# Routing tile by tile inside the attention loop of a token embedder, attention and expert kernel

## The chip, the cores and the metric

The kernel runs on one core of a Trainium2 chip. The metric is the device time of one execution in microseconds (us). Before the change it is 2218.14 us, the median of three runs (2217.45 to 2220.81). One more execution was recorded by the profiler; the rows below come from that one.

The core has five engines with queues of their own, worked off in order: PE (TensorE, matmuls; its weight loads are shown as PEld), DVE (VectorE), ACT (ScalarE), POOL (GpSimd) and SP (SyncE, which issues transfers). They meet through semaphores: an instruction adds to one when it is done, and another queue waits until it has reached a value.

## The reference

64 examples give 25 image tokens and 32 text tokens each, so 57 tokens of width 192. Attention and a mixture of experts follow:

```python
h = concatenate([image_tokens(x), text_tokens(x_txt)], axis=1)      # 64 x 57 x 192
h = h + attention(layernorm(h))                                     # 8 heads of width 192
h = h + experts(layernorm(h))

# experts, on the 3648 rows xf
router_logits = einsum('th,eh->te', xf, Wr)                         # 8 experts
topk_vals, topk_idx = top_k(router_logits, 2)
routing_weights = softmax(topk_vals)
h = gelu(einsum('th,efh->etf', xf, Wi) + bi)
expert_out = einsum('etf,ehf->eth', h, Wo) + bo
out = sum over the two chosen experts of weight * expert_out
```

## The kernel before, in words

The program is a row of blocks, each with a part for every engine, and an engine goes on to the next block when all have ended theirs: `image_stage`, `text_stage`, `attention_stage`, `routing_stage`, `expert_stage`.

**Attention** (line 477) walks over 16 groups of four examples; the first two and the last two are written out, the others are a hardware loop. Two examples make one tile of 114 rows, so there are 32 tiles, two in a group. Inside a group the index j runs over the four examples, and every engine has a `body` with the same j. While a group's attention is computed, the next group's projections are made in the same iterations: PE's `body` (line 835) does, for each j, `scores` of example j, two blocks of `project_in` for the next group, for odd j `project_out` of a finished tile, a third block, `project_values`, `turn_probs` and (after two more blocks) `mix_values` of the example before, and a sixth block. For j = 0 `turn` stands ahead of all this. ACT (line 923) takes the blocks out of a PSUM ring of two slots (`take_blocks`, lines 902 to 907), makes the exponentials, and takes the mixed values (`take_mixed`, lines 917 and 919) between the fifth and the sixth block. DVE (line 1024) does the softmax's reductions, moves the values out, and for odd j adds the residual (line 988), takes statistics and writes the normalised rows (`out_normalise`, line 1003) into the tensor `rows`, which holds all 32 tiles. POOL adds the value bias (line 730), computes reciprocal deviations (lines 723 and 725) and adds a bias to the residual. SP stores and loads values and rows.

**Routing** (line 1624) starts when attention has ended. In eight batches of four tiles it turns the rows with PE (line 1764), copies them out with ACT (line 1812; line 1814 makes a second copy of the rows), multiplies with the router's weights (line 1774), and DVE finds the two highest experts and counts how many earlier rows chose each (lines 1832 to 1850). PE sums the counts over rows (lines 1784 and 1786), DVE adds the start of each expert's region and so has a place for each row and choice (lines 1861 to 1870). POOL then scatters the rows to these places in DRAM with two indirect DMAs a tile (line 1749). After the last batch the counts give the places of eight blocks of pad rows, which SP writes (line 1730), and the table of 64 slots that the expert stage works through (lines 1885 to 1909).

**Experts** (line 1914) takes the slots one after the other: SP loads 128 rows and, where the expert changes, its weights.

Of the kernel before, what the change touches and what calls it, by code (L numbers as in the profile page):

```python
# [8 lines left out]
I32 = mybir.dt.int32  # L9
# [460 lines left out]

PAIR = 2 * SEQ
# [5 lines left out]
def attention_stage(nc, io, rows, wait_carrier):  # L477
# [14 lines left out]
    SLOTS = BLOCKS + 1  # L492
# [10 lines left out]
    with ExitStack() as ctx:  # L503
# [41 lines left out]
        outT_rest = sb("outT_rest", [2 * SMALL, 2, HEADS // 2, PAIR])  # L545
        ring_ps = ps("ring_ps", [128, 2, 512])
# [4 lines left out]
        proj_ps = ps("proj_ps", [PAIR, 512])  # L551
# [40 lines left out]
        h1_stored = [sem("h1_stored_even"), sem("h1_stored_odd")]  # L592

        def over_groups(eng, body):

            body(0, 0, 0)
            body(1, 1, 0)
            with eng.Fori(1, groups // 2 - 1) as k:
                body(k * 2, 0, k)
                body(k * 2 + 1, 1, k)  # L600
# [19 lines left out]
        def _(sp):  # L620
# [46 lines left out]
            sp.dma_start(proj_w[:], io["proj_w"]).then_inc(proj_w_loaded, 16)  # L667
            store_values(0, range(2 * PIECES))
# [19 lines left out]
            over_groups(sp, body)  # L688
            store(groups - 1, 1)
            for par in range(2):  # L690
                sp.wait_ge(h1_stored[par], 16 * (groups // 2))

        @block.gpsimd
        def _(pool):
# [36 lines left out]

            def body(group, par, k):
# [11 lines left out]
                out_rstd_of(group * 2)  # L744

            rstd_of(0)
# [3 lines left out]
            out_rstd_of(TILES - 1)  # L750

        @block.tensor
        def _(pe):
            def ring_slot(group, par, s):

                n = group * SLOTS + s
                if not (isinstance(n, int) and n < 2):
                    pe.wait_ge(ring_read, n - 1)
                return ring_ps[:, (par * SLOTS + s) % 2, :]
# [15 lines left out]
            def project_in(group, par, blk):  # L775
                slot = ring_slot(group, par, 1 + blk)
                if blk == 0:
                    pe.wait_ge(ring_read, group * SLOTS + 1)
# [46 lines left out]
            def project_out(pair, pair_par):  # L825
# [5 lines left out]
                for n, x in enumerate(operands):  # L831
                    mm = pe.matmul(proj_ps[:, 0:D], x, proj_w[:, n, :], start=(n == 0), stop=(n == len(operands) - 1))
                mm.then_inc(proj_done, 1)

            def body(group, par, k):

                for j in range(GB):
# [4 lines left out]
                    if j == 0:  # L842
                        if more:
                            turn(group + 1, 1 - par)
                        pe.wait_ge(ring_read, (group + 1) * SLOTS)
# [1466 lines left out]
```

## Time and profile before

| | |
|---|---|
| Median of three runs | 2218.14 us |
| Profiled execution, its own time | 2219.94 us |
| Its span, first to last instruction | 2217.8 us |
| Mean granted clock of TensorE | 0.927 |
| PE busy | 1923.1 us, 87% |
| DVE busy | 1098.6 us, 50% |
| ACT busy | 929.5 us, 42% |
| POOL busy | 408.2 us, 18% |

Busy shares are averages over five stages with different limits, so a change in one stage is read from that stage. "Granted clock" is the share of full speed at which TensorE was let run; it has two levels, 0.50 and 1.00 in the rows (1.2 and 2.4 GHz), and a figure between them is a mean over a stretch. Rows of the timeline give the start, the duration, the engine, the line, the operation with output and input, and in brackets the idle time ahead of it and what ended it. "x8" means that so many neighbouring instructions were merged in one row. Matmuls overlap: the start of the next row says when PE went on.

### The profile page before, as it was taken

Reading aid. Unit: us, or ns where it says so; the run is one execution under the profiler, and the core shown is the slowest. Engines: PE = TensorE matmul, PEld = TensorE weight load, DVE = VectorE, ACT = ScalarE, POOL = GpSimd, SP = SyncE. Lnnn points to the kernel's source line nnn. Section 1 sums busy time; section 2 is a strip of 40 time slices with the busy share of each in tenths; the row PEclk is TensorE's granted clock in tenths of the full one; section 3 lists DMA queues with packets and bytes.
Section 4 is the critical chain, followed back from the end, with each engine's and each line's share of the span. In section 5 each row is a group of like instructions: output and inputs, shape, how many; then the busy total and the mean of one; then the engine's idle time right before and its main releaser. Section 6 shows DMA issues by size and latency. Waiting matters only on the chain. (4 is left out here: it accounts for less than half of the span.)

```text
span 2217.8 us, 41566 instructions
## 1 busy us (share of the span) xinstructions
PE 1923.1 (87%) x14658; PEld 1487.6 (67%) x14658; DVE 1098.6 (50%) x2159; ACT 929.5 (42%) x1794; POOL 408.2 (18%) x405
## 2 busy tenths in 40 slices
PE   8999989659999994599999999999996619988888
PEld 4656555324454453378888888888886618888888
DVE  6999898056666665244444444444443421111111
ACT  2565555322222230546656655655651303323222
POOL 1000000040100000012121222222221661223223
PEclk9999999879999997789999999999998558989999
DMA  5687867420000001322222222222221224442432
GB/s 137 175 208 194 205 169 190 111 56 14 7 14 6 20 0 36 124 68 67 65 69 69 69 61 67 60 69 69 72 58 44 52 71 119 90 123 45 113 82 30
DMA packets 143009, 182.92 MB, mean 82 GB/s; under 512 B 15932, under 2 KB 114368, under 8 KB 140338
## 3 DMA queue, kind: packets, MB, share of 16 engines
q1 hardware_dynamic: 127766, 167.58, 28.0%
q0 software_dynamic: 15104, 13.58, 3.9%
q8 instruction: 75, 1.23, 0.2%
q14 instruction: 64, 0.52, 0.1%
HBM read 172.49 MB, written 63.08 MB: 106 GB/s over the span
## 5 line engine op out<-in xcount | busy, mean ns | idle before, releaser
L1608 DVE SCALAR_TENSOR_TENSOR img_sb_acc<-img_sb_y,img_sb_par,img_sb_acc 128x1152 f32<-128x1152 f32 x240 | 319.9, 1414 | 0.0
L2063 PE MATMUL moe_ps_up_ps<-moe_sb_xT,moe_sb_up_w 96*128 96x128 f32 x1536 | 200.6, 292 | 38.0 <-DMA moe_sb_up_b<-in_up_b 37.8
L2063 PEld LDWEIGHTS moe_ps_up_ps<-moe_sb_xT,moe_sb_up_w 96*128 96x128 f32 x1536 | 194.8, 206 | 44.2 <-issue 38.7
L2110 ACT ACTIVATE moe_sb_hidden<-moe_ps_up_ps,moe_sb_up_b 128x128 f32<-128x128 f32 x384 | 113.0, 365 | 252.3 <-PE moe_ps_up_ps L2063 252.3
L730 POOL TENSOR_TENSOR att_sb_v_rows<-att_sb_v_rows,att_sb_v_b 114x768 f32<-114x768 f32 x64 | 116.8, 1825 | 507.2 <-DMA att_sb_v_rows<-v_dram 507.2
L902 ACT ACTIVATE att_sb_big<-att_ps_ring_ps,att_sb_qk_b 128x228 f32<-128x228 f32 x256 | 168.4, 693 | 89.8 <-PE att_ps_ring_ps L781 89.6
L781 PE MATMUL att_ps_ring_ps<-att_sb_xnT_high,att_sb_qkv_w_high 128*128 128x228 f32 x768 | 193.3, 277 | 0.0
L781 PE MATMUL att_ps_ring_ps<-att_sb_xnT_high,att_sb_qkv_w_low 128*128 128x228 f32 x768 | 175.4, 310 | 17.8 <-ACT att_sb_big L902 7.4
L255 PE MATMUL txt_ps_ring_ps<-txt_sb_xnT,txt_sb_in_w 96*96 96x512 f32 x384 | 179.0, 613 | 11.2 <-DVE txt_sb_conv L383 9.0
L1356 PE MATMUL img_ps_ring<-img_sb_x,img_sb_w 45*64 45x288 f32 x1920 | 147.5, 462 | 13.3 <-ACT img_sb_tok L1540 7.1
L2037 POOL DMA_INDIRECT out_dram<-moe_sb_result,moe_sb_x x64 | 98.9, 1545 | 290.6 <-DVE moe_sb_result L2137 212.7
L781 PEld LDWEIGHTS att_ps_ring_ps<-att_sb_xnT_high,att_sb_qkv_w_high 128*128 128x128 f32 x768 | 149.3, 194 | 0.0
L255 PEld LDWEIGHTS txt_ps_ring_ps<-txt_sb_xnT,txt_sb_in_w 96*96 96x96 f32 x384 | 61.9, 167 | 124.9 <-issue 86.9
L781 PEld LDWEIGHTS att_ps_ring_ps<-att_sb_xnT_high,att_sb_qkv_w_low 128*128 128x128 f32 x768 | 118.6, 192 | 36.4 <-ACT att_sb_big L902 15.8
L2122 DVE COPY moe_sb_xT<-moe_ps_turned_ps 96x256 f32<-96x256 f32 x64 | 26.9, 421 | 228.9 <-PE moe_ps_turned_ps L2051 228.9
L2074 PE MATMUL moe_ps_down_ps<-moe_sb_down,moe_sb_hidden 128*128 128x192 f32 x768 | 138.2, 331 | 2.1 <-DMA moe_sb_down<-in_down_w 2.0
L821 PE MATMUL att_ps_out_ps<-att_sb_probsT,att_sb_v_rows 114*128 114x114 f32 (+1 forms) x1024 | 130.3, 274 | 5.3 <-DVE att_sb_probsT L1013 5.3
L1356 PEld LDWEIGHTS img_ps_ring<-img_sb_x,img_sb_w 45*64 45x64 f32 x1920 | 87.7, 152 | 66.5 <-issue 22.6
L2074 PEld LDWEIGHTS moe_ps_down_ps<-moe_sb_down,moe_sb_hidden 128*128 128x128 f32 x768 | 126.4, 194 | 2.6 <-issue 2.6
L821 PEld LDWEIGHTS att_ps_out_ps<-att_sb_probsT,att_sb_v_rows 114*128 114x128 f32 (+1 forms) x1024 | 114.9, 164 | 18.4 <-DVE att_sb_probsT L1013 6.4
L905 ACT ACTIVATE att_sb_small<-att_ps_ring_ps,att_sb_qk_b 64x228 f32<-64x228 f32 x128 | 88.0, 687 | 92.5 <-PE att_ps_ring_ps L781 90.9
L267 PE MATMUL txt_ps_ring_ps<-txt_sb_ssm,txt_sb_dt_w 96*96 96x512 f32 x288 | 126.2, 593 | 0.0
(180 smaller groups left out, 3527.6 us busy)
## 6 DMA issues: line engine op xcount, KB each, us to landing
moe_sb_down<-in_down_w SPq DMA_DIRECT2D x64, 672.0 KB
moe_sb_up_w<-in_up_w SPq DMA_DIRECT2D x64, 576.0 KB
v_dram<-att_sb_v_tok SPq DMA_DIRECT2D x96, 228.0 KB
att_sb_v_rows<-v_dram SPq DMA_DIRECT2D x64, 342.0 KB
img_taps_dram<-img_sb_taps SPq DMA_DIRECT2D x40, 540.0 KB, 7.5
img_sb_cols<-img_taps_dram SPq DMA_DIRECT2D x40, 540.0 KB, 6.6
img_sb_x<-in_img_x SPq DMA_DIRECT2D x80, 236.2 KB, 4.4
img_sb_y_swapped<-img_sb_y SPq DMA_DIRECT2D x20, 341.7 KB, 9.0
```

The source lines that it names most:

```text
L255: mm = pe.matmul(ring_ps[:, (g * (IN + C) + k) % 4, :], in_w[:, h, k * HALF:(k + 1) * HALF], xnT[:, h, :], start=(h == 0), stop=(h == 1))
L267: mm = pe.matmul(ring_ps[:, (g_now * (IN + C) + IN + m) % 4, :], dt_w[:, c, m * HALF:(m + 1) * HALF], ssm[:, g % 2, c, :], start=(c == 0), ...
L730: pool.tensor_tensor(v_rows[:, j % 2], v_rows[:, j % 2], v_b[:], ALU.add).then_inc(v_ready, 1)
L781: mm = pe.matmul(slot[:, 0:GT], w[:, h, blk, :], x, start=(n == 0), stop=(n == 4))
L821: mm = pe.matmul(out_ps[0:(BIG, SMALL)[h], h, p * PAIR:(p + 1) * PAIR], v_rows[:, j % 2, p, features], probsT[:, p, :], start=True, stop=True)
L902: act.activation(wide[:, 2 * cp + third, :], slot, ACT.Identity, bias=qk_b[:, blk:blk + 1]).then_inc(ring_read, 1)
L1356: mm = pe.matmul(out[full_half(c), h, 0:2 * RPX], w0[64 * h:64 * h + IN_ROWS, dx, :], rows[:, :, dx:dx + REG], start=(dx == 0), stop=(dx = ...
L1608: done = dve.scalar_tensor_tensor(out, src, w, out, ALU.mult, ALU.add)
L2037: pool.indirect_dma_start(io["out"], bass.IndirectOffsetOnAxis(x[:, i, D:D + 1].bitcast(U32), 0), result[:, i % 2, :], None, compute_op=AL ...
L2063: mm = pe.matmul(up_ps[:, (i % 2) * 2 + b, (m - b * HB) * SLOT:(m - b * HB + 1) * SLOT], up_w[:, i % 2, h, m * 128:(m + 1) * 128], xT[:, i ...
L2074: mm = pe.matmul(down_ps[:, i % 2, 0:D], hidden[:, i % 2, m, :], down[:, i % 2, m * D:(m + 1) * D], start=(m == 0), stop=(m == FB - 1))
L2110: act.activation(hidden[:, i % 2, m, :], up_ps[:, (i % 2) * 2 + m // HB, (m % HB) * SLOT:(m % HB + 1) * SLOT], ACT.Gelu, bias=up_b[:, i % ...
```

## The change

The routing stage is gone, and its work for one tile at a time stands in the attention stage's queues. The normalised rows are kept in a ring of four tiles, both copies next to each other; a slot of the ring is written again when its scatters have landed. PSUM space of the output projection's bank holds the turned rows, the logits and the places. For each tile the steps are spread over the iterations: rows turned and logits made at even j, the two experts chosen by DVE at the next odd j, the counts summed and the places made at the next even j, and the scatters issued by POOL after that. The last three tiles are finished behind the loop; there too stand the pads and the slot table, whose operations are unchanged. One more pair of groups is written out ahead of the hardware loop. The constants are loaded with the attention stage's own.

```diff
+        rows = sb("rows", [PAIR, RING, 2, ROW])          # RING = 4
+        proj_ps = ps("proj_ps", [128, 512])
+        hT_ps = proj_ps[0:HALF, D:D + 2 * PAIR]
...
 SP, ahead of the loop
+            for dst, name in ((router_w, "router_w"), (earlier, "earlier"), ...):
+                sp.dma_start(dst[:], io[name]).then_inc(route_loaded, 16)
 SP, behind the loop
             store(groups - 1, 1)
+            sp.wait_ge(pad_at_ready, 1)
+            for e in range(EXPERTS):
+                at = sp.value_load(pad_at[0:1, e:e + 1], min_val=e * REGION, max_val=e * REGION + TOKENS)
+                sp.dma_start(io["dispatch"][bass.ds(at, SLOT), :], pad_rows[:]).then_inc(pads_stored, 16)
...
 POOL
+            def dispatch(tile, at):
+                pool.wait_ge(shares_set, tile + 1)
+                pool.wait_ge(dest_ready, tile + 1)
+                pool.wait_ge(doubled, tile + 1)
+                pool.sem_inc(wait_carrier, 1)
+                for n in range(2):
+                    pool.indirect_dma_start(io["dispatch"], bass.IndirectOffsetOnAxis(dest[:, at, n:n + 1], 0),
+                                            rows[:, at, n, :], None).then_inc(scattered[at], 16)
             def body(group, par, k):
                 bias_values(group, 0)
                 bias_values(group, 1)
                 if reached(group, 1):
                     out_rstd_of(group * 2 - 1)
+                if reached(group, 2):
+                    dispatch(group * 2 - 3, (2 * par + 1) % RING)
                 bias_values(group, 2)
...
                 out_rstd_of(group * 2)
+                if reached(group, 1):
+                    dispatch(group * 2 - 2, (2 * par + 2) % RING)
...
 PE
+            def turn_row(tile, at):
+                pe.wait_ge(out_normed, tile + 1)
+                if reached(tile, 1):
+                    pe.wait_ge(place_read, tile)
...
+                for h in range(2):
+                    last = pe.transpose(hT_ps[:, h * PAIR:(h + 1) * PAIR], rows[:, at, 0, h * HALF:(h + 1) * HALF],
+                                        ident[0:PAIR, 0:PAIR])
+                last.then_inc(h_turned, 1)
+            def logits_of(tile):
+                pe.wait_ge(hT_ready, tile + 1)
+                for h in range(2):
+                    mm = pe.matmul(logits_ps, hT[:, h, :], router_w[:, h, :], start=(h == 0), stop=(h == 1))
+                mm.then_inc(logits_done, 1)
+            def place_of(tile, odd):
+                pe.wait_ge(before_ready, tile + 2)
+                pe.wait_ge(h1_ready, tile + 2)
+                pe.matmul(place_ps, earlier[:, 0, :], either[:], start=True, stop=False)
+                pe.matmul(place_ps, earlier[:, 1, :], before[:, odd, :], start=False, stop=True).then_inc(placed, 1)
             def body(group, par, k):
...
                     scores(b, par, j)
+                    if j == 0 and reached(group, 2):
+                        place_of(group * 2 - 3, 1)
+                    elif j == 2 and reached(group, 1):
+                        place_of(group * 2 - 2, 0)
...
                     if j % 2 == 1 and reached(b, 3):
+                        if reached(group, 1):
+                            pe.wait_ge(logits_ready, group * 2 - 1 + j // 2)
                         project_out(group * 2 + (j // 2 - 1), (j // 2 + 1) % 2)
                     if more:
                         project_in(group + 1, 1 - par, j * BPS + 2)
                         project_values(group + 1, values[0])
+                    if j % 2 == 0 and reached(group, 1):
+                        turn_row(group * 2 - 2 + j // 2, (2 * par + 2 + j // 2) % RING)
...
                         mix_values(b - 1, last_j)
                     if more:
                         project_in(group + 1, 1 - par, j * BPS + 5)
+                    if j % 2 == 0 and reached(group, 1):
+                        logits_of(group * 2 - 2 + j // 2)
...
 ACT
+            def take_row(tile, at):
+                act.wait_ge(h_turned, tile + 1)
+                if reached(tile, 1):
+                    act.wait_ge(logits_done, tile)
+                act.activation(hT[:], hT_ps.rearrange("p (h n) -> p h n", h=2), ACT.Copy).then_inc(hT_ready, 1)
+                act.activation(rows[:, at, 1, 0:D], rows[:, at, 0, 0:D], ACT.Copy).then_inc(doubled, 1)
             def body(group, par, k):
...
                         take_mixed(b - 1, group * 2 + ((j + 1) // 2 - 1), (j - 1) % GB)
                     if more:
                         take_blocks(group + 1, 1 - par, range(j * BPS + 5, (j + 1) * BPS))
+                    if reached(group, 1):
+                        if j % 2 == 0:
+                            take_row(group * 2 - 2 + j // 2, (2 * par + 2 + j // 2) % RING)
+                        else:
+                            ratio_of(group * 2 - 2 + j // 2)
...
 DVE, odd j: take_logits ahead of the row maxima; top_two, top_places, top_numbers, pick, pick_either
 between the steps of the softmax, ahead of out_normalise and normalise; count_on at the end
 DVE, even j: take_place behind the shift, number_rows ahead of the turned probabilities, first_share,
 own_places, second_share, sum_places, set_dest between the steps of the softmax
+            def out_normalise(tile, par, t, at, use):
+                if reached(use, 1):
+                    dve.wait_ge(scattered[at], use * 32)
+                    dve.sem_inc(wait_carrier, 1)
...
 PE, behind the loop
             turn_probs(BATCH - 1, GB - 1)
+            place_of(TILES - 3, 1)
+            turn_row(TILES - 2, 2)
             mix_values(BATCH - 1, GB - 1)
+            logits_of(TILES - 2)
+            pe.wait_ge(logits_ready, TILES - 1)
             project_out(TILES - 1, 1)
+            place_of(TILES - 2, 0)
+            turn_row(TILES - 1, 3)
+            logits_of(TILES - 1)
```

## Rows read from the trace of the kernel before

**Rows 1.** Busy time by stretch: stretch, length, busy (instructions) of PE, PEld, DVE, ACT, POOL, PEclk, DMA, GB/s.
```profile
1709.22:1826.80 117.58, 45.03 (x227) 41.35 (x226) 41.58 (x283) 20.21 (x72) 73.36 (x69) 0.52 0.23 61
1100.00:1650.00 550.00, 530.59 (x3998) 487.20 (x3997) 253.72 (x597) 324.76 (x566) 124.27 (x137) 1.00 0.23 66
```
**Rows 2.** Groups by line, POOL, routing stage: count, busy us, mean ns, idle before.
```profile
L1749 POOL DMA_INDIRECT dispatch_dram<-rows,rt_sb_dest x32 | 35.8, 1120 | 24.6 <-ACT rt_sb_second L1814 15.1 <-issue 9.4
```
**Rows 3.** Timeline, all engines, end of the routing stage.
```profile
1821.96 1.12 POOL L1749 DMA_INDIRECT dispatch_dram<-rt_sb_second,rt_sb_dest  x1 [0.30 <-issue]
1826.80 0.34 SPq L1974 DMA_DIRECT2D moe_sb_ident<-in_ident  x1
```
**Rows 4.** Timeline, PE, end of an iteration j = 0.
```profile
1340.36 2.07 PE L821 MATMUL att_ps_out_ps<-att_sb_probsT,att_sb_v_rows 114*128 114x114 f32 x16
1342.36 0.49 PE L781 MATMUL att_ps_ring_ps<-att_sb_xnT_high,att_sb_qkv_w_low 128*128 128x228 f32 x2
...
1343.02 0.36 PE L801 MATMUL att_ps_score_ps<-att_sb_big 128*114 128x114 f32 x2
```
**Rows 5.** Timeline, ACT, the same stretch.
```profile
1342.47 0.56 ACT L917 ACTIVATE att_sb_outT<-att_ps_out_ps 128x456 f32<-128x456 f32 x1 [1.30 <-PE att_ps_out_ps L821]
1342.92 0.71 ACT L919 ACTIVATE att_sb_outT_rest<-att_ps_out_ps 64x228 f32<-64x228 f32 x2
1343.65 0.67 ACT L905 ACTIVATE att_sb_small<-att_ps_ring_ps,att_sb_qk_b 64x228 f32<-64x228 f32 x1
1344.34 0.69 ACT L907 ACTIVATE att_sb_small<-att_ps_ring_ps,att_sb_qk_b 64x228 f32<-64x228 f32 x1
```
**Rows 6.** The routing's PE passes (timeline) and ACT's copy (groups by line).
```profile
1780.80 1.59 PE L1774 MATMUL rt_ps_logits_ps<-rt_sb_router_w,rt_sb_xnT 96*114 96x8 f32 x8
1785.28 0.56 PE L1784 MATMUL rt_ps_place_ps<-rt_sb_either,rt_sb_earlier 114*114 114x32 f32 x2 [2.89 <-DVE rt_sb_either L1847]
1785.66 0.57 PE L1786 MATMUL rt_ps_place_ps<-rt_sb_before,rt_sb_earlier 114*114 114x32 f32 x2
...
L1812 ACT ACTIVATE rt_sb_xnT<-rt_ps_turned_ps 96x228 f32<-96x228 f32 x32 | 11.3, 353 | 45.4 <-PE rt_ps_turned_ps L1764 45.4
```
**Rows 7.** Timeline, end of attention and the last batch of routing: PE, DVE, SP.
```profile
1707.76 1.46 PE L832 MATMUL att_ps_proj_ps<-att_sb_proj_w,att_sb_outT_rest 128*114 128x192 f32 x8
1711.80 0.38 DVE L1003 TENSOR_SCALAR rows<-att_sb_h,att_sb_out_mv,att_sb_out_rstd 114x192 f32<-114x192 f32 x1 [1.24 <-POOL att_sb_out_rstd L725]
...
1782.42 0.19 DVE L1832 COPY rt_sb_logits<-rt_ps_logits_ps 114x32 f32<-114x32 f32 x1 [3.63 <-PE rt_ps_logits_ps L1774]
1787.59 0.16 DVE L1887 CAST rt_sb_pad_at<-rt_sb_pad_at_f 1x8 int32<-1x8 f32 x1
1788.77 8.46 SPq L1730 DMA_DIRECT2D dispatch_dram<-rt_sb_pad_rows  x8
1794.76 0.32 DVE L1909 CAST slots<-rt_sb_table 1x192 int32<-1x192 f32 x1
```
**Rows 8.** Timeline, PE, start of a group in the loop.
```profile
1332.09 0.60 PE L766 MATMUL att_ps_ring_ps<-att_sb_ident,att_sb_xn 114*128 114x114 f32 x4 [0.34 <-DVE att_sb_xn L973]
1333.69 0.45 PE L801 MATMUL att_ps_score_ps<-att_sb_big 128*114 128x114 f32 x2 [1.00 <-ACT att_sb_small L907]
```
**Rows 9.** Busy time by stretch, PE: stretch, length, busy us (instructions), PEclk, DMA, GB/s.
```profile
230.80:233.10 2.30, 0.00 (x1) 1.00 0.98 199
1886.60:1888.40 1.80, 0.00 (x0) 1.00 0.48 65
...
233.10:243.10 10.00, 9.19 (x76) 0.66 0.87 245
1888.40:1898.40 10.00, 9.94 (x63) 0.83 0.19 34
1686.00:1696.00 10.00, 9.96 (x51) 0.66 0.14 40
1667.50:1677.50 10.00, 8.37 (x67) 1.00 0.23 73
```

More of the change, by code:

```diff
@@ L466, in _ @@
             final_norm(3)
+EXPERTS = 8
+F = 768
+ROW = D + 2
+SLOT = 128
+SLOTS = (2 * TOKENS + EXPERTS * (SLOT - 1)) // SLOT
+REGION = TOKENS + SLOT
+SPARE = EXPERTS * REGION
+RING = 4
 PAIR = 2 * SEQ
@@ L750, in _ @@
             out_rstd_of(TILES - 1)
+            for tile in range(TILES - 3, TILES):
+                dispatch(tile, tile % RING)
+            for at in range(RING):
+                pool.wait_ge(scattered[at], 16 * 2 * (TILES // RING))
         @block.tensor
@@ new lines, in count_on, with number_rows @@
+            def count_on(tile, odd):
+                dve.wait_ge(either_ready, tile + 1)
+                dve.tensor_tensor(before[:, 1 - odd, :], before[:, odd, :], either[:], ALU.add).then_inc(before_ready, 1)
+            def number_rows(tile, at):
+                dve.tensor_copy(rows[:, at, :, D].bitcast(I32), token_no[:, bass.ds(tile, 1)].to_broadcast([PAIR, 2]))
+                dve.wait_ge(ratio_ready, tile + 1)
+                dve.tensor_scalar(one_plus[:], ratio[:], 1.0, None, ALU.add).then_inc(dest_step, 1)
@@ new lines, in choose, with place_rows @@
+            def choose(tile, odd):
+                take_logits(tile)
+                top_two(tile)
+                top_places(tile)
+                top_numbers(tile)
+                pick(tile)
+                pick_either(tile)
+                count_on(tile, odd)
+            def place_rows(tile, at):
+                number_rows(tile, at)
+                first_share(tile, at)
+                take_place(tile)
+                second_share(tile, at)
+                own_places(tile)
+                sum_places(tile)
+                set_dest(tile, at)
@@ L1026, in body @@
                     b = group * GB + j
+                    new, choosing = group * 2 - 2 + j // 2, j % 2 == 1 and reached(group, 1)
+                    old, old_at = (group * 2 - 3, (2 * par + 1) % RING) if j == 0 else (group * 2 - 2, (2 * par + 2) % RING)
+                    placing = j % 2 == 0 and reached(group, 2 if j == 0 else 1)
                     if j == 0 and exists(group, 1):
                         take_turned(group + 1, 1 - par)
+                    if choosing:
+                        take_logits(new)
                     p = probs[:, j % 2]
@@ L1036, in body @@
                     dve.tensor_tensor(p, score, wide(row_max), ALU.subtract).then_inc(shifted, 1)
+                    if placing:
+                        take_place(old)
                     if j % 2 == 1 and reached(b, 3):
@@ L1084, in _, with chained @@
             out_statistics(TILES - 1, 1, 1)
-            out_normalise(TILES - 1, 1, 1)
+            place_rows(TILES - 2, 2)
+            out_normalise(TILES - 1, 1, 1, 3, TILES // RING - 1)
+            choose(TILES - 1, 1)
+            steps = 0
+            def chained(instruction):
+                nonlocal steps
+                steps += 1
+                instruction.then_inc(table_step, 1)
+                dve.wait_ge(table_step, steps)
+            dve.wait_ge(placed, TILES)
+            chained(dve.tensor_copy(counts[:], count_ps[0:1, :]))
```

504 lines of the change are left out of this document (217 added, 287 removed).

## The prediction

> **What bounds the kernel now.** I read the table by stage first, then the waits and the timeline of the stage that the change dissolves, then one group of the attention loop on each engine. Between 1100 and 1650 us TensorE (PE) is busy 530.59 of 550 us at the full granted clock, VectorE (DVE) 46%, ScalarE (ACT) 59%, GpSimd (POOL) 23% [rows 1]: the loop is bound by PE, and what is put into PE's queue there is paid for. From PE's last output projection (end 1707.76 + 1.46 = 1709.22) to the first instruction of the expert stage at 1826.80 lie 117.6 us [rows 1, 3, 7], and there the bound is POOL: 64 scatters (32 of the line shown and as many of the second copy) of 1.12 us with some 0.3 us between them, one after the other until 1821.96 [rows 2, 3]. PE runs at 0.52 of its clock in that stretch.
>
> **What the change takes away.** The 64 scatters go into the loop, where POOL is idle 77% of the time. What is left after the loop is one tile's chain. From 1709.22: residual, statistics and output norm end at 1711.80 + 0.38, 2.96 us [rows 7]; DVE also finishes the placing of tile 30 in between (seven small operations of about 0.2 us, POOL's part hides half): 3.8. Turn of the row, copy, logits at half clock: two transposes and four passes at 0.2 us, a copy of 0.35, handovers: 2.0 [rows 6]. From the logits in PSUM to the pads' addresses it is 1782.42 to 1787.75, 5.3 us, for four tiles [rows 7]; for one tile, and with the placing put behind, I take 4. Then SP sends eight pad blocks, each after loading its address: first at 1788.77, for 8.46 us, and the last must land: 11.2 from the addresses on [rows 7]. DVE's table takes 7.3 us (to 1794.76 + 0.32) [rows 7], and the last tile's placing and two scatters less than 8, beside it. Block change 0.6. Together 21.6 us (bounds 18 and 27), so **117.6 - 21.6 = 96 us saved**. The removed block's start is within the 117.6; its six loads go to SP ahead of the loop, behind the projection weights, where SP then waits for PE's first values: nothing, and 3 us if that cover were gone (six issues of some 0.5 us).
>
> **What it adds on PE.** Per tile two transposes, four logit passes, four placing passes. The trace has these at half clock only: eight logit passes in 1.59 us, two placing passes from 1785.28 to 1785.66 [rows 6], some 0.2 us each; at the full clock 0.1 (bounds 0.05, if only the 8 columns counted, and 0.2, as measured). Groups 1 to 14 run 28 turns and logits and 27 placings: 28 x 0.6 + 27 x 0.4 = **27.6 us** (14 to 55).
>
> **What it adds as a wait.** This decides. At the end of iterations j = 0 and j = 2 PE must wait for `hT_ready`, and the copy that gives it (`take_row`) stands in ACT's queue behind `take_mixed` and the sixth block of `take_blocks`. In the trace PE ends the mix at 1342.36, runs the sixth block's five matmuls and is at the next scores at 1343.02 [rows 4]. ACT starts `take_mixed` at 1342.47 and works without a pause to 1344.34 + 0.69 = 1345.03 [rows 5]; the copy (0.35) [rows 6] and a handover follow: 1345.43. So PE stands for **2.4 us, 28 times: 67.5 us** (bounds 1.9 and 3.0 each: the copy overlapped, or a turn late by 0.6). Scores, the next two blocks and the rest of PE's queue stand behind it. Nothing gives this back: PE's other stalls in a group are 0.34 for the norm and 1.00 for ACT's last block at the group's start [rows 8], and that ACT chain again starts with the mix, so it keeps its length.
>
> **Costed at nothing.** DVE's new operations of j = 1 and 3 (top two, places, counts; some 1.2 us of small operations, partly in bubbles) delay `normalise`, whose turn PE awaited 0.34 us; up to 1.0 us of this lies under the wait for ACT that follows [rows 8], and beyond it each microsecond costs 14 us. `place_of` stands behind the scores, and its counts are set when DVE ends the iteration before, about 1 us earlier; `project_out`'s wait for the logits' copy comes after scores and two blocks. POOL's two scatters a tile (2 x 1.42 us) stand before the next bias additions, which wait for their loads anyway; DMA is at 23% [rows 1]. If POOL were late, mixing would be late; I keep 0, with 20 us as the upper end. The ring wait of `out_normalise` is for a scatter four tiles old: 0. In the last group ACT has no blocks, the stall is some 1.6 us, and `turn_row` waits for DVE's placing: two tiles at 3 us and 2 us for the last projection, **8 us** (4 to 12).
>
> **The clock.** A PE stall also costs the clock here. In the before trace PE stood still 2.3 us at 230.8, and its granted clock then fell to 0.5: 0.66 in the next 10 us, which is 6.8 us at the lower of the two levels (1.2 instead of 2.4 GHz) [rows 9]. Three stalls of 1.9 to 2.3 us stand in the trace outside the routing, the first and the last in [rows 9], and all three were followed by a fall; of nine between 1.5 and 1.9 us three were, as the one before 1686, while the one before 1667.5 was not [rows 9]. The falls inside dense work lasted 3.4 us (three, as at 1888.4) or 6.8 us (two, as at 1686), on average 4.8. PE works at half rate then, so half of it is lost, 2.4 us. For stalls of 2.4 us I take three in four: 21 x 2.4 = **50 us** (0 to 28 x 3.4 = 95).
>
> **Sum.** -96 + 27.6 + 67.5 + 8 + 50 = +57 us on the profiled execution's own 2219.94 (span 2217.8): 2277; that execution is 1.8 us above the median of the runs, so **2275 us**, 2.6% slower.
>
> **Rivals.** (a) The clock stays at its upper level. Then +7 us: 2225. For it: the six shorter stalls without a fall. Against it: the three longest with one. The Trainium skill, TensorE: Matmul & The Clock Gate, section "Why this matters for your kernels", warns only of idle gaps longer than any stall counted here; by that rule alone the clock would stay up and the sum would be this rival's. The fall after 230.8 disagrees with it, which is why I give it 0.17 and not more. (b) Every stall is followed by a fall of 6.8 us: 7 + 95 = +102, 2320; 0.15. For it: two of five falls were that long, and behind the stall come logits and scores, as behind the one at 1686. (c) **Faster**: the stall doesn't appear, because ACT reaches the row's copy by the time PE comes to the logits. Then neither clock nor wait costs: -96 + 27.6 + 3 = -65, 2153. It decides at 2.2 us of stall and clock together per tile (96 - 28 - 8 = 60 us over 28 tiles): below that the change gains. For it: ACT is idle 41% of the loop [rows 1]. Against it: that idle time lies elsewhere in the iteration, and the four operations ahead of the copy run back to back [rows 5]. 0.12. (d) The change doesn't do what it says: the scatters don't fit beside the loads and still end after the pads. POOL's idle share speaks against it; under 0.02, within the others.
>
> **How the numbers follow.** Forecast 0.56 (2240 to 2305 on its own), (a) 0.17, (b) 0.15, (c) 0.12. The range goes from 2216 to 2322: it leaves out (c) and the tails of (a) and (b). Differences under 0.2% (4.4 us) can't be told from none. Faster: (c) and the lowest part of (a), 0.13; the same: the part of (a) about 2218, 0.06; slower 0.81.
>
> **What will show it.** Right: PE idle some 2.4 us before the logits in each of 28 tiles, released by ACT's row copy; the loop's end 95 to 165 us later; granted clock of the loop at 0.85 to 0.95; the stretch from the last projection to the expert stage near 22 us, ending with the pads; POOL's scatters spread over the loop. Wrong: the logits' wait ended by another releaser or under 1 us; a loop clock of 1.00 (then a) or under 0.83 (then b); bias additions on POOL released by POOL instead of their loads; a tail over 30 us.

## The result, and the profile after

The changed kernel takes 2301.1 us (median of 4 runs, 2291.4 to 2304.2) against 2217.8 us before: 1.036 times as long, 95% interval 1.034 to 1.039. It is slower, as forecast; the forecast of 2275 us was 26 us short, the range of 2216 to 2322 us holds the time. The profiled execution took 2304.24 us, its span is 2302.4 us.

The stages of the changed kernel, PE alone; columns are stretch, length, busy us (instructions), granted clock, DMA share, GB/s:

```profile
955.00:1910.10 955.10, 856.91 (x5666) 0.87 0.20 57
1910.10:1930.00 19.90, 2.83 (x17) 0.62 0.26 77
1930.00:2302.40 372.40, 328.34 (x2432) 0.94 0.40 90
```

The stretch behind the loop has shrunk from 117.6 us [rows 1] to 20.4, and the loop has grown by far more; its clock is 0.87, where it was 1.00 [rows 1]. Put end to end, from the trace rows of either kernel (first turn of the attention's second group, end of the last projection, first instruction of the expert stage, end):

| stretch | before | after | difference | forecast |
|---|---|---|---|---|
| up to the second group | 953.9 | 950.5 | -3.5 | 0 |
| to the end of the last projection | 755.3 | 959.7 | +204.4 | +153 |
| to the expert stage | 117.6 | 20.4 | -97.2 | -96 |
| expert stage | 391.0 | 371.9 | -19.1 | 0 |
| span | 2217.8 | 2302.4 | +84.6 | +57 |

What PE waits for in the changed loop (waits grouped by waiter and releaser: us in total, times, longest):

```profile
PE att_ps_proj_ps L961 <- ACT att_sb_hT L1085: 63.0, 28, 2.3
PE att_ps_ring_ps L878 <- DVE att_sb_xn L1153: 14.6, 14, 1.1
PE att_ps_ring_ps L893 <- ACT att_sb_big L1060: 4.3, 19, 0.5
PE att_ps_score_ps L913 <- ACT att_sb_small L1065: 3.9, 14, 1.1
```

The first row is the predicted wait, for the row's copy, 28 times 2.25 us. The second has grown from 0.34 us a group [rows 8] to 1.1, and the fourth has shrunk from 1.00 to 0.2: together they are as long as before. One such wait in ACT's and PE's timelines (start, us, engine, line, operation), the answer to [rows 4, 5]:

```profile
1338.39 0.56 ACT L1075 ACTIVATE att_sb_outT<-att_ps_out_ps 128x456 f32<-128x456 f32 x1 [1.24 <-PE att_ps_out_ps L933]
1338.85 0.71 ACT L1077 ACTIVATE att_sb_outT_rest<-att_ps_out_ps 64x228 f32<-64x228 f32 x2
1339.58 0.68 ACT L1063 ACTIVATE att_sb_small<-att_ps_ring_ps,att_sb_qk_b 64x228 f32<-64x228 f32 x1
1340.27 0.67 ACT L1065 ACTIVATE att_sb_small<-att_ps_ring_ps,att_sb_qk_b 64x228 f32<-64x228 f32 x1
1340.96 0.36 ACT L1085 ACTIVATE att_sb_hT<-att_ps_proj_ps 96x228 f32<-96x228 f32 x1
```

```profile
1341.37 0.81 PE L961 MATMUL att_ps_proj_ps<-att_sb_router_w,att_sb_hT 96*114 96x8 f32 x4 [2.26 <-ACT att_sb_hT L1085]
...
1360.01 0.60 PE L878 MATMUL att_ps_ring_ps<-att_sb_ident,att_sb_xn 114*128 114x114 f32 x4 [1.13 <-DVE att_sb_xn L1153]
1360.83 0.45 PE L913 MATMUL att_ps_score_ps<-att_sb_big 128*114 128x114 f32 x2 [0.21 <-ACT att_sb_small L1065]
```

The logits at 1341.37 and what follows them run at half speed; behind the turn at 1360.01 the scores begin at full speed, and the clock falls at 1362.0. The granted clock around three waits (PE, columns as above): behind the one at 1315.21, behind the one at 1341.37, behind the turn's at 1360.01:

```profile
1316.00:1326.00 10.00, 10.00 (x75) 1.00 0.18 59
1341.00:1349.00 8.00, 7.63 (x37) 0.57 0.09 29
1362.00:1369.00 7.00, 7.00 (x31) 0.51 0.19 64
```

Read through the loop in steps of 1 us, the clock stands at its lower level for 243 us in 39 stretches, against 12 us in two before (the first of either began ahead of the loop). Of the 28 waits for the row's copy 23 have such a fall (9 of 14 in j = 0, all in j = 2), 126 us in sum; it begins between 0.7 us ahead of the wait's end and 1.3 us behind it. 13 more falls, 85 us, stand at the group's start: 12 begin up to 2.1 us behind a turn's wait of 1.0 to 1.1 us, one, in the first group with routing work, behind a wait for ACT of that length, where the turn's was 0.2. 31 us lie in the last group. Half of low time is lost: a group takes 47.74 us before, so 53.9 with 4.5 for its two waits and 1.7 for its passes (worked out below), and the groups with 13.7 us at the lower level took 60.7, those with 17.1 us 62.2.

The tail, the answer to [rows 7], ends with the pads, as the last projection's end is 1910.13:

```profile
1908.67 1.46 PE L944 MATMUL att_ps_proj_ps<-att_sb_proj_w,att_sb_outT_rest 128*114 128x192 f32 x8
...
1918.53 0.25 DVE L1404 CAST att_sb_pad_at<-att_sb_pad_at_f 1x8 int32<-1x8 f32 x1
1919.81 8.79 SPq L778 DMA_DIRECT2D dispatch_dram<-att_sb_pad_rows  x8
1922.03 1.28 POOL L829 DMA_INDIRECT dispatch_dram<-att_sb_rows,att_sb_dest  x1 [0.30 <-issue]
1925.75 0.25 DVE L1427 CAST slots<-att_sb_table 1x192 int32<-1x192 f32 x1
1930.56 0.35 SPq L2017 DMA_DIRECT2D moe_sb_ident<-in_ident  x1
```

### The profile page after: what moved, and what is told of

Same layout as the page of the kernel before. It is cut to its first block and busy times, and to the rows that moved or that the text cites. A ratio compares the mean times of both kernels' runs of the same rounds, so it can differ in the third digit from the quotient of the medians.

```text
span 2302.4 us, 42195 instructions
## 1 busy us (share of the span) xinstructions
PE 2010.3 (87%) x14754; PEld 1577.9 (69%) x14754; DVE 1111.7 (48%) x2453; ACT 934.8 (41%) x1818; POOL 412.9 (18%) x405
## 5 line engine op out<-in xcount | busy, mean ns | idle before, releaser
L2106 PE MATMUL moe_ps_up_ps<-moe_sb_xT,moe_sb_up_w 96*128 96x128 f32 x1536 | 194.6, 286 | 29.7 <-DMA moe_sb_up_b<-in_up_b 29.5
L893 PE MATMUL att_ps_ring_ps<-att_sb_xnT_high,att_sb_qkv_w_high 128*128 128x228 f32 x768 | 220.3, 306 | 0.0
L2106 PEld LDWEIGHTS moe_ps_up_ps<-moe_sb_xT,moe_sb_up_w 96*128 96x128 f32 x1536 | 189.0, 201 | 35.7 <-issue 28.7
L893 PE MATMUL att_ps_ring_ps<-att_sb_xnT_high,att_sb_qkv_w_low 128*128 128x228 f32 x768 | 197.3, 343 | 14.4 <-ACT att_sb_big L1060 6.1
L893 PEld LDWEIGHTS att_ps_ring_ps<-att_sb_xnT_high,att_sb_qkv_w_high 128*128 128x128 f32 x768 | 172.4, 225 | 0.0
L893 PEld LDWEIGHTS att_ps_ring_ps<-att_sb_xnT_high,att_sb_qkv_w_low 128*128 128x128 f32 x768 | 139.8, 225 | 31.0 <-ACT att_sb_big L1060 10.5
L1205 DVE COPY att_sb_v_tok<-att_ps_v_ps 114x512 f32<-114x512 f32 x96 | 66.1, 689 | 150.1 <-PE att_ps_v_ps L902 150.1
L913 PE MATMUL att_ps_score_ps<-att_sb_big 128*114 128x114 f32 x512 | 124.4, 335 | 5.8 <-ACT att_sb_small L1065 5.8
```

The source lines that it names most:

```text
L893: mm = pe.matmul(slot[:, 0:GT], w[:, h, blk, :], x, start=(n == 0), stop=(n == 4))
L913: pe.matmul(out, big[:, par, 0, r], big[:, par, 1, r], start=True, stop=False)
L2106: mm = pe.matmul(up_ps[:, (i % 2) * 2 + b, (m - b * HB) * SLOT:(m - b * HB + 1) * SLOT], up_w[:, i % 2, h, m * 128:(m + 1) * 128], xT[:, i ...
```

## The experiments

Times are medians; "before" was timed beside each (2218 to 2223 us). The theory: PE's wait for the row's copy is the price, by itself and by the clock that falls behind it. The main rival: the added work is the price.

**The row's copy earlier.** ACT has the copy ahead of `take_mixed`; the wait should vanish.

```
                    if more:
                        take_blocks(group + 1, 1 - par, range(j * BPS + 1, j * BPS + 5))
+                   if j % 2 == 0 and reached(group, 1):
+                       take_row(...)              # the copy of hT alone
                    if reached(b, 1):
                        take_mixed(...)
...
-                           take_row(...)
+                           double_row(...)        # its second copy stays here
```

> ACT's copy of the turned row is put ahead of take_mixed, where ACT waits 1.2 us for PE anyway; the copy into the second row stays where it was. PE then finds hT ready. Theory A (wait and clock are the price): the 28 waits go (62 us) and the 23 falls behind them with the last group's (78 us). With A1 (the turn wait makes its own falls) 42 us of the clock stay: 2301 - 140 = 2160. With A2 (they come only with the others) 2118. Rival B (the price is the added work: PE passes, DVE's and POOL's operations): no more than the wait itself goes and something takes its place: 2240 or above.

Measured: 2148.9 us, 0.970 of before (0.967 to 0.972). Its stages, and what PE still waits for in the loop:

```profile
955.00:1751.20 796.20, 747.89 (x5659) 0.99 0.24 68
1751.20:1771.60 20.40, 2.82 (x17) 0.63 0.26 75
1771.60:2143.60 372.00, 328.54 (x2432) 0.94 0.40 90
```

```profile
PE att_ps_ring_ps L878 <- DVE att_sb_xn L1159: 14.6, 14, 1.1
PE att_ps_out_ps L933 <- DVE att_sb_probsT L1202: 12.9, 10, 1.5
PE att_ps_ring_ps L893 <- ACT att_sb_big L1060: 7.9, 32, 0.5
PE att_ps_score_ps L913 <- ACT att_sb_small L1065: 3.9, 14, 1.1
```

One copy moved ahead of five operations takes 152 us off. The wait is gone and up to the last group no fall is left, although the turn's wait is the same as before (A2), and the added work stays (against B). The time lies 30 us above A2's: a wait that was not there before has come up, `probsT`, 12.9 us, and the last group's clock, which A2 counts as saved, is still low for 17 us, of which half is lost.

**PE works while it waits.** Ten matmuls that nobody reads, ahead of the logits' wait.

```
             def logits_of(tile):
+                for _ in range(10):
+                    pe.matmul(fill_ps, earlier[:, 0, :], earlier[:, 1, 0:56], start=True, stop=True)
                 pe.wait_ge(hT_ready, tile + 1)
```

> Ahead of the wait for hT_ready PE runs ten matmuls (114x114 by 56 columns, constants in, a spare corner of score_ps out) whose results nobody reads: PE waits as long as before, but it works while it waits. In the changed kernel the loop's trace shows 28 waits of 2.25 us; 23 of them are followed by a fall of the granted clock (126 us low in all), 13 more falls (88 us low) stand behind the wait for the turn at the group's start, now 1.1 us instead of 0.34, and 31 us low lie in the last group. Half of the low time is lost. Theory A1 (standing still costs the clock, and the turn wait does it on its own): the falls behind the logits' wait go, those at the group's start stay: 2301 - 63 to 78 = about 2230, loop clock 0.95. Theory A2 (the falls at the group's start come only with the others): all go, 2301 - 120 = about 2180, loop clock 0.99. Rival B (the clock falls for another reason than PE's standing): loop clock stays 0.87 and the time 2300 or above.

Measured: 2251.2 us, 1.015 of before (1.013 to 1.018), loop clock 0.96. The rest of the wait is `PE att_ps_proj_ps L967 <- ACT att_sb_hT L1091: 7.5, 25, 0.3`, so PE comes on no earlier, and yet 50 us are won: at least that much of the price was the clock, since nothing else was changed. The lower level fell from 243 us to 72 up to the loop's end: seven stretches, 38 us, up to 1760 us and 34 us in the last group. That is less than the nearer theory, A1, leaves, and still the time is 20 us above it: 8.5 us went to the new wait for `probsT` and 2.7 to a longer tail; where the rest went is not shown.

**A shorter wait.** The copy between `take_mixed` and the sixth block.

```
                         take_mixed(...)
+                   if j % 2 == 0 and reached(group, 1):
+                       take_row(...)
                    if more:
                        take_blocks(group + 1, 1 - par, range(j * BPS + 5, (j + 1) * BPS))
```

> ACT's copy of the turned row is put behind take_mixed but ahead of the sixth block, two activations of 0.68 us earlier than in the changed kernel: the wait should be 2.25 - 1.36 = 0.9 us. If a wait of 0.9 us costs only itself, the time is that of the kernel with the copy ahead of take_mixed plus 28 x 0.9 = 25 us: 2145 to 2185. If it also costs the clock, as the 1.1 us wait at the group's start did: 2301 - 38 = 2263 or little below.

Measured: 2202.2 us, 0.994 of before (0.992 to 0.996), between the two. The waits are as forecast:

```profile
PE att_ps_proj_ps L961 <- ACT att_sb_hT L1085: 22.8, 26, 0.9
```

That is 25 us for 28, as the first theory has it, and no fall stands behind one of them. But the loop's clock is 0.95: in eight groups running, from 1261 to 1651 us, one fall of 6.8 us stands behind the turn's wait at the group's start, and in the four groups ahead of them and the one behind none, with the same 1.0 to 1.1 us. So here that wait has falls behind it without one of 2.25 us beside it, as A1 has it, in some groups.

**The passes twice.** On the kernel with the copy early.

```
-                for h in range(2):
+                for h in (0, 1, 0, 1):          # transposes, logits; placing likewise
```

> As the kernel with the copy ahead of take_mixed, but PE does every added pass twice: two transposes, four logit passes and four placing passes more per tile, results the same. By the prediction's 0.1 us a pass: 27.6 us above that kernel, the clock at its level or higher. By the lower bound 14, by the upper 55. If the passes hide in waits of PE that stand there anyway: under 8.

Measured: 2187.7 us, 38.7 above that kernel. This is no clean price: the loop's clock fell to 0.95, some 34 us of loss more than in that kernel by the two clocks, and 8 us of waits for `probsT` were filled. The next kernel gives a better one.

**DVE's copy of the token number.** In the kernel with the copy early, DVE and POOL stand so at the start of a group:

```profile
1353.71 0.69 DVE L1211 COPY att_sb_v_tok<-att_ps_v_ps 114x512 f32<-114x512 f32 x1 [2.44 <-PE att_ps_v_ps L902]
1354.32 1.75 DVE L1248 COPY att_sb_rows<-att_sb_token_no 114x2 int32 x1
1355.98 0.14 DVE L1250 TENSOR_SCALAR att_sb_one_plus<-att_sb_ratio 114x1 f32<-114x1 f32 x1
1356.04 0.62 DVE L1202 COPY att_sb_probsT<-att_ps_probsT_ps 114x456 f32<-114x456 f32 x1
```

```profile
1354.21 1.82 POOL L821 TENSOR_TENSOR att_sb_v_rows<-att_sb_v_rows,att_sb_v_b 114x768 f32<-114x768 f32 x1 [7.24 <-DMA att_sb_v_rows<-v_dram]
```

Two numbers a partition take 1.75 us, to the end of POOL's addition at 1356.03. The Trainium skill, SBUF — State Buffer, section "Who interferes with whom", says that VectorE in its two-port modes, which copies can enter, and GpSimd exclude each other for a whole instruction, and the later one blocks; the trace agrees, as ten of this kernel's 32 copies took 1.3 to 1.8 us, and each of these began while an addition of POOL ran and ended 0.03 us behind it, while the others took 0.14 to 0.18. That the copy ran in such a mode no run shows. The edit:

```
                     if placing:
                         take_place(old)
+                        number_rows(old, old_at)
...
-                    if placing:
-                        number_rows(old, old_at)
```

> As the kernel with the row's copy ahead of take_mixed (2149), and DVE's number_rows(old) is put right behind take_place(old), where DVE then waits 2.4 us for PE. In that kernel's trace the first instruction of number_rows, a copy of two int32 numbers a partition, took 1.75 us in iteration j = 0 instead of 0.16: it ended 0.04 us behind POOL's bias addition of 1.82 us, which had begun 0.11 us ahead of it; PE then waited 1.2 to 1.4 us for probsT behind it, 14 times in 15.8 us. Theory (the copy stands still while POOL's addition runs): at its new place no addition runs, PE's waits go, 2149 - 16 = about 2133. Rival (the copy is slow by itself, by its register-held column): it stays at 1.75 us wherever it stands, the wait goes all the same because it lies in idle time: the time is the same 2133, but the copy still measures over 1 us. Second rival (PE only waits elsewhere, for ACT): 2146 or above.

Measured: 2146.0 us, 0.967 of before (0.964 to 0.969). The copy takes at most 0.16 us in all 32 tiles, so it was POOL and not the operand; the wait for `probsT` is gone from the loop. But the time is hardly better than 2148.9: groups take 49.4 us instead of 51.1 where the clock holds, and in five of them a fall now stands behind the turn's wait and makes 52.2 (the expectation's six counted one too many). The gain went to the clock. From the undisturbed groups the passes' price can be read: 49.4 - 47.74 = 1.7 us for the 20 passes of two tiles, 0.08 each, 23 us in 14 groups.

**The scatters twice**, the second into a tensor that nothing reads:

```
+                    pool.indirect_dma_start(io["dispatch_too"], ..., rows[:, at, n, :], None).then_inc(scattered[at], 16)
```

> As the kernel with the row's copy ahead of take_mixed (2149), but every row is scattered twice, the second time into another DRAM tensor that nothing reads: two more scatters on POOL for each of 32 tiles, some 2.8 us a tile. If POOL's scatters lie beside its waits for the values, as the prediction costed them: 2149, at most 5 more for those behind the loop. If they are on the path, 30 x 2.8 = 85 more: 2234. If they only stand in DVE's way now and then: 10 to 20 more.

Measured: 2158.0 us, 0.971 of before (0.969 to 0.974), 9 above the kernel with the copy early. The stretch behind the loop grew from 20.4 to 26.7 us. Groups without a fall take 49.6 us; the right measure is the 49.4 of the kernel with `number_rows` moved, for here too the copy takes at most 0.18 us in all tiles: POOL comes to its additions at other times, and DVE's copy no longer meets them. So the doubled scatters cost 0.2 us a group in the loop.

**DVE's choosing behind normalise.**

```
                     if j == 3 and exists(group, 2):
                         normalise(group + 2, par)
                     if choosing:
+                        if j == 3:
+                            top_numbers(new); pick(new); pick_either(new)    # no longer ahead
                         count_on(new, j // 2)
```

> As the kernel with the row's copy early and number_rows moved, and in iteration j = 3 DVE's top_numbers, pick and pick_either come behind normalise, so that xn is ready some 0.5 us earlier and PE's wait for the turn falls from 1.1 us to 0.6. Theory (by the prediction: under PE's wait for ACT's last block at the group's start, DVE's delay is hidden): that wait grows by as much, the time is the same within 4 us. Rival: each turn comes earlier and nothing gives it back: 14 x 0.5 = 7 us less. In both the loop keeps its clock; should falls appear, some 3.4 us for each fall of 6.8 us.

Measured: 2171.9 us, 0.977 of before (0.974 to 0.979): a miss for both. The turn's wait kept its 1.1 us. DVE's last operations ahead of a turn and POOL's second scatter in this kernel, then DVE's last in the kernel before:

```profile
1408.16 0.64 DVE L1192 TENSOR_SCALAR att_sb_rows<-att_sb_h,att_sb_out_mv,att_sb_out_rstd 114x192 f32<-114x192 f32 x1
1409.30 0.86 DVE L1159 TENSOR_SCALAR att_sb_xn<-att_sb_h_in,att_sb_mv,att_sb_rstd 114x64 f32<-114x64 f32 x2
1409.04 1.12 POOL L829 DMA_INDIRECT dispatch_dram<-att_sb_rows,att_sb_dest  x1 [0.30 <-issue]
```

```profile
1331.40 0.54 DVE L973 TENSOR_SCALAR att_sb_xn<-att_sb_h_in,att_sb_mv,att_sb_rstd 114x64 f32<-114x64 f32 x2
```

DVE ends at 1410.16, and so does the scatter, 1409.04 + 1.12. In each of the 13 groups that scatter at this place, here and in the changed kernel, the last operation of `normalise` ends within 0.02 us of POOL's second scatter and takes 0.64 us instead of 0.31. The output's normalisation takes 0.64 us here, 0.48 in the changed kernel and 0.37 before. So the scatter, and not DVE's choosing, says here when PE can turn; what the wait would be without it no run shows.

At four of the loop's jumps back DVE stood for nothing that the profile names (waits of DVE; then its timeline at one):

```profile
DVE att_sb_xnT_low L1168 <- issue: 30.0, 4, 8.0
```

```profile
1353.18 0.17 DVE L1245 TENSOR_TENSOR att_sb_before<-att_sb_before,att_sb_either 114x8 f32<-114x8 f32 x1
1361.31 0.40 DVE L1168 TENSOR_TENSOR att_sb_xnT_low<-att_ps_ring_ps,att_sb_xnT_high 128x228 fp32r<-128x228 f32 x1 [7.96 <-issue]
```

PE then waited 4.4 to 6.4 us for `xnT`. The code has the same length and place as in the kernel without the edit; why DVE stood there is open.

**The expert stage, first try.** All kernels with the changed front take 372 to 375 us there, before takes 391. Here the kernel before has 155 filling matmuls behind its routing.

```
                       ).then_inc(counted, 1)
+            for _ in range(155):
+                pe.matmul(turned_ps[:, 0, 0:2 * PAIR], earlier[:, 1, 0:HALF], earlier[...], start=True, stop=True)
```

> The kernel before, with 155 matmuls on PE behind its last matmul of the routing (228 columns, constants in, a free PSUM bank out), some 38 us, so that PE works in the stretch in which POOL scatters instead of standing for 43 us. It is for the expert stage, which takes 391 us in the kernel before and 372 in the changed kernel and in all its variants so far. Theory W (in the kernel before the stage begins with PE's clock low for 20.6 us, in the others for 11.3 to 11.8, because PE stood longer, and the loads of the weights then fall worse): the stage shortens by 5 to 19 us, 2200 to 2214. Rival (it is not the clock at the start: the order or place of the dispatched rows or of the loads): the stage stays at 388 to 391, 2216 to 2220.

Measured: 2241.5 us, 1.010 of before (1.007 to 1.012). The filler ran 62.5 us instead of 38 and so put the stage off by 23; that is the loss. The stage took 390.8 us. PE came to it at full clock (1.00 from 1800 to 1849), but from 4 us into the stage its clock was low for 17 us, against 21 in the kernel before: the filler took away little of what theory W is about, and the run says little on it.

**The expert stage, second try.** Instructions of SP are moved, nothing else.

```
             sp.wait_ge(pads_stored, 16 * (EXPERTS + 1))
+            for _ in range(64):
+                sp.sem_inc(consts_set, 1)
```

> The kernel before, with 64 increments of a semaphore that nobody reads on SP, at the end of its routing program, where SP waits for POOL's scatters anyway; nothing else is touched. They move the code of SP's loop over the slots of the expert stage to where it lies in the changed kernel (62 instructions further on). It is for the expert stage, 391 us in the kernel before and 372 in all the others with the changed SP program: in the kernel before SP pauses 4.5 to 4.8 us instead of 1.9 between a load of rows and the next load of weights, five times, every eighth slot, and 33 packets of instructions are loaded in the stage instead of 8. Theory (SP's loop loads code again at each jump back, and the weights come late): the five pauses go, 8 packets, the stage takes 372, the time is 2219 - 19 = 2200. Rival (place or order of the dispatched rows, or the start of the stage): the stage stays at 391 and the time at 2219 to 2221.

Measured: 2204.1 us, 0.992 of before (0.990 to 0.993), the stage 372.6 us. In the kernel before, SP's pause at a jump back (SP's timeline), 4.8 us long, and the stage's queue of instructions (packets, MB, share):

```profile
1972.38 0.33 SPq L1981 DMA_DIRECT2D moe_sb_x<-dispatch_dram  x1
1977.47 0.35 SPq L1995 DMA_DIRECT2D moe_sb_up_w<-in_up_w  x1
```

```profile
q14 instruction: 33, 0.27, 0.2%
```

and that queue with SP's code moved:

```profile
q14 instruction: 8, 0.07, 0.1%
```

The stage's 19 us are thus no work of the routing's new place: the changed SP program is 62 instructions longer, and the loop over the slots lies otherwise. Not all of them are the loop's. Kernels with the changed SP program whose clock is low for the stage's first 18 to 22 us take 374.4 to 375.2 us there, those with some 12 us 371.9 to 372.4. In this run, too, these first microseconds went from 21 to 12. So some 3 us go with the clock at the stage's start, as in theory W, and some 16 with SP's code. The Trainium skill, Runtime: NRT & Kernel Launch, section "Instruction fetch mechanics", says that code comes in pages of 256 instructions, that two stand by, and that a jump to a page which isn't there waits for its load. By an estimate from that page, counted from the program's start, the loop lies over three pages before (instructions 995 to 1297) and over two after (1057 to 1359): the trace agrees, with 33 packets against 8.

**A filler for the turn's wait.** On the kernel with both copies moved, five matmuls of 56 columns ahead of `turn`:

```
+                            if reached(b, 1):
+                                pe.wait_ge(shifted, b)
+                            fill(5)
                             turn(group + 1, 1 - par)
```

> As the kernel with the row's copy early and number_rows moved (2146), and PE runs five matmuls that nobody reads (114x114 by 56 columns, some 0.2 us each) ahead of its wait for the turn at the group's start, which is 1.14 us there. In that kernel's trace 6 of 12 groups have a fall of the granted clock at that place (52.2 us a group instead of 49.4). Theory (PE's standing makes the falls): the falls at the group's start go, 2146 - 6 x 2.8 = 2129. Rival (they come from elsewhere, or the filler only lengthens PE's work): 2142 to 2150.

and on the changed kernel itself:

> The changed kernel itself (2301), with the same five matmuls ahead of the wait for the turn and nothing else: the waits for the row's copy stay. Its trace has 13 falls at the group's start, 88 us low, and 23 behind the logits' wait. Theory (each long wait makes its own falls; the turn's wait is 1.1 us since DVE's choosing stands ahead of normalise): 2301 - 42 = 2259, some 23 falls left. Rival (the falls at the group's start follow from the others and need no wait there): the filler changes nothing, 2290 to 2303.

Measured: 2172.5 us (0.977 of before, 0.975 to 0.979) and 2306.7 us (1.039, 1.036 to 1.041), both against the theory in time. In both PE stood at the loop's jumps back, in the first so:

```profile
PE att_ps_ring_ps L883 <- issue: 11.1, 4, 3.7
...
PE att_ps_score_ps L876 <- issue: 6.4, 4, 1.8
```

Falls stand behind those jumps; at the other group starts of either trace, where the filler left 0.2 us of the wait, there is none in the loop. In the second the low time of the loop went from 243 to 191 us, which is 26 us; 18 us of stalls and 4.7 us of new waits for `probsT` ate most of it, so that the loop won 5.6, and the start and the expert stage each took some 3.4 us more.

**One filling matmul, and PE's code moved.** One of 512 columns, and 115 increments ahead of the attention.

```
                 slot = ring_slot(group, par, 0)
+                if not (isinstance(group, int) and group == 0):
+                    pe.matmul(slot[0:PAIR, :], earlier[:, 0, :], proj_w[...], start=True, stop=True)
                 pe.wait_ge(normed, group + 1)
...
+            for _ in range(115):
+                pe.sem_inc(wait_carrier, 1)
```

> As the kernel with the row's copy early and number_rows moved (2146), with one filling matmul (114x114 by 512 columns, some 0.9 us) instead of five ahead of the wait for the turn, and 115 increments of a semaphore on PE ahead of the attention, so that PE's loop begins 128 instructions further on than in that kernel; with five small matmuls it began 80 further on, and PE stood 1.6 and 2.8 us for nothing but its own issue at each jump back of the loop. Theory (the filler keeps the clock up, and those stalls came from where the code lay): no stall at the jump, no falls at the group's start, 2146 - 6 x 2.8 = 2129. Rival (more code in the loop makes the stall at the jump wherever it lies): some 4.4 us and a fall at each of six jumps, 2155 to 2172.

Measured: 2136.2 us, 0.964 of before (0.963 to 0.965), the fastest of all, 7 us above the theory.

```profile
955.00:1735.80 780.80, 757.14 (x5708) 0.99 0.25 70
1735.80:1756.30 20.50, 2.83 (x17) 0.63 0.26 74
```

```profile
PE att_ps_score_ps L916 <- ACT att_sb_small L1070: 4.2, 14, 0.6
PE att_ps_ring_ps L881 <- DVE att_sb_xn L1164: 2.0, 11, 0.2
```

All groups from the third on take 49.2 to 49.5 us and no fall is left ahead of the last one. PE does 0.9 us of useless work a group and is faster for it: all five runs (2130 to 2139 us) lie below the lowest of the six without it (2141). Whether the stalls at the jump (four in this loop, not six) went by the place of the code or by its length isn't told apart.

## Why the prediction was right, and where it was not

- **Saved behind the loop: 96.** Measured 97.2, ending with the pads, as worked out.
- **The wait for the row's copy: 67.5.** Measured 63.0 in 28 tiles, with the releaser and the queue that were named. Moving the copy shows that it decides: with it early the change wins 3%. Rival (c), faster, needed just this order.
- **PE's passes: 27.6.** 23 by the undisturbed groups.
- **The clock: 50.** This is the mis-sized term: (243 - 12) / 2 = 116 us, above its upper bound of 95. Behind the waits that were meant it is 63 (23 falls instead of 21, 5.5 us long instead of 4.8). 41 more come from the step "costed at nothing" on DVE: the turn's wait did grow to 1.1 us and ACT's did shrink, so its time was hidden, but 12 falls then stood behind it. The prediction priced that delay in waiting time alone, and it laid it to DVE's new operations, where the last one of `normalise` ended with POOL's scatter. Which groups the falls hit is open: with the row's waits gone or short and the turn's wait unchanged there were none, five or eight. The last group lost 15 by its clock, and of the 8 us for its waits the loop's growth leaves 204 - 63 - 116 - 23 = about 2. So the loop's end came 201 us later and not 95 to 165; its clock of 0.87 lies within the band of 0.85 to 0.95.
- **The clock stays up, rival (a).** The Trainium skill, TensorE: Matmul & The Clock Gate, section "Why this matters for your kernels", warns of idle gaps longer than all waits of the changed loop; the traces disagree, since waits of 2.25 and 1.1 us had falls behind them. The prediction's own case against it was misread: the stall at 230.8 lasted 3.1 us, to this row of the kernel before, and the clock fell 2.3 us into it, so it is no case against the page.

```profile
233.91 2.67 PE L1408 MATMUL img_ps_ring<-img_sb_cols,img_sb_w 96*64 96x360 f32 x8 [3.11 <-DMA img_sb_cols<-img_taps_dram]
```

  The stall at 1886.6 [rows 9], 2.0 us in the trace, is one. Length alone does not decide: of 28 equal waits five had no fall, and of the turn's 13 waits of 1.0 to 1.1 us none, five, eight or twelve had one, by kernel.
- **Scatters, ring wait, loads: 0.** Right for POOL's queue: its bias additions wait for their loads (59 times, 443 us; once, 8.6 us, for DVE), and doubled scatters cost 0.2 us a group. Not foreseen is that DVE's `normalise` ends only with POOL's second scatter, 0.33 us longer in its last operation than before, of the 0.8 by which the turn's wait grew.
- **Not in the sum: the expert stage.** -19 us, some 16 by SP's code and 3 with the clock at its start, which no step spoke of. Against a kernel before with SP's code in the same place, 19 us faster, the change costs some 102 us, not 83. That the time lies well inside the range is thus partly luck: without these 19 us it would be 2320, at the range's end. The profiled execution's miss of 27 us is thus +51 in the loop, less 19 here, 1 in the tail, and 3.5 at the start, which took 949 to 956 us in the kernels here.

## What to carry to other kernels

A small copy that the bounding engine waits for belongs where its engine stands idle, not at the end of its queue: here that one place makes 6.6%. Price a new wait of TensorE by the granted clock behind it as well as by its length, also where it only takes another wait's place; if it can't be removed, work that nobody reads can be cheaper than standing. And where a stage that was not touched changes its time, compare the packets of instructions and the pauses at the loop's jumps before looking for a cause in the data.

## What the runs showed of the hardware

- PE's granted clock fell behind waits of 1.1 and 2.25 us in an otherwise dense loop, mostly for 3.4 or 6.8 us; equal waits did or did not have a fall behind them.
- A copy of two int32 a partition on VectorE took 1.3 to 1.8 us instead of 0.16 where an addition on GpSimd had begun before it, and ended 0.03 us behind that addition (ten of ten).
- The last `normalise` operation on VectorE took 0.64 us instead of 0.31 beside a scatter of GpSimd and ended with it, in each of 13 groups.
- Moving a loop of 302 SP instructions by 62 was worth some 16 us over five jumps back: some 4.7 us of pause at a jump became some 2, and 33 packets of code became 8. PE and DVE showed stalls of 1.5 to 8 us at their own jumps, in some kernels only.
